# Weight casts of a state-space and feed-forward kernel: one bulk cast by DMA against 288 chunks cast on GpSimd between the scan's steps

## The chip, the cores and the metric

One Trainium2 chip, all 8 cores. Each core runs the same program on 2 of the 16 sequences and shares nothing with the others. The metric is the device time of the slowest core in microseconds.

## What is computed

```python
def ssm(x, A, B, C, D, gamma, beta):        # D_MODEL 1024, D_STATE 128
    xB = jnp.einsum('bsd,nd->bsn', x, B)
    def step(state, xb_t):
        state = jnp.tanh(state @ A.T + xb_t)
        return (state, state)
    _, states = jax.lax.scan(step, init, jnp.swapaxes(xB, 0, 1))
    y = jnp.einsum('bsn,dn->bsd', states, C) + D * x + x
    return layernorm(y) * gamma + beta

def ffn(x, w1, s1, w2, s2, h1, sh1, h2, sh2, w3, s3):   # 1024 -> 4096 -> 4096 -> 4096 -> 1024
    h = silu((x @ w1.T) * s1) * ((x @ w2.T) * s2)
    h = gelu((h @ h1.T) * sh1)
    h = gelu((h @ h2.T) * sh2)
    return (h @ w3.T) * s3

xn = layernorm(x)                            # x is (16, 2048, 1024) f32
out = x + ssm(xn, ...) + ffn(xn, ...)
```

The weights of the feed-forward part are f32 in memory: w1 and w2 16 MB each, h1 and h2 64 MB each, w3 16 MB. The kernel multiplies in bf16, so every core writes a bf16 copy of all of them to memory of its own (w1b, w2b, h1b, h2b, w3b) and reads those copies, once for each of its 8 token tiles.

## The kernel before, in words

Each engine has one list of instructions that it works through in the order in which the Python code emits them. `wait(eng, sem, val)` puts a wait into an engine's list, `op` an instruction that raises a semaphore when it is done, and `dop` a DMA, with a wait in front of it for the DMA before it on the same semaphore. A DMA that is emitted for "sync" stands in SP's list, one for "gpsimd" in POOL's. Whatever stands in a list behind a wait, waits too.

**Start.** SP loads ten constants one after the other (L201 to L210, all on the semaphore cld), and VectorE starts when the tenth is there (L211). SP then loads three rows that TensorE and VectorE spread over the partitions (L228 to L243). POOL meanwhile issues three DMAs that cast h1, h2 and w3 as a whole from f32 memory to bf16 memory (L251), and then the loads of x (L281).

**Phase 1, the loop of L276.** 32 blocks of 128 tokens: load x on POOL's queue (L281), layer norm (L285 to L305), transpose (L318), multiply by B (L335), keep the product in xB. Behind each block come two chunks of w1 or w2 (emit_w12cast): SP loads 128x1024 f32 into one of two slots of wcin (L262), VectorE casts it into wcout (L268), SP waits for the cast and stores the slot (L272).

**The scan, L730.** NBURN + 512 = 560 steps, n = 0 to 559. The two sequences of a core are cut into four pieces each, which run side by side as 8 columns; 48 steps of run-in stand ahead of each piece. A step is a chain over three engines: TensorE's 128x8 matmul (L735), VectorE's addition of xB (L738), ScalarE's tanh (L741), and the next step needs its result.

**Work put between the steps.** The feed-forward part of token tile 0 is a chain of generators, prefix_gen. From step 96 on, every second step calls `next(PFX)`, which emits the next piece of it on all engines. The first 8 pieces are gen_a (L420): load x on POOL's queue (L427), normalise on VectorE (L433), transpose (L445). The next 64 are gen_l1 (L462): for each m of 32, SP loads a slice of w1b and of w2b into l1ring (L503, L506), and TensorE does 8 matmuls of 128x512 for each (L520, L526). So the loads for m are emitted at step n = 112 + 4m. Then comes gen_h (L542), once for h1 and once for h2: for each m one load of 1 MB into hring (L565) and 32 matmuls (L576), in four pieces of 8; its load for m is emitted at step n = 240 + 8m. What is left when the scan ends is emitted behind it. The pieces stand in TensorE's and VectorE's lists between the steps, so a piece that waits holds up the scan.

**After the scan** come the ssm output's statistics (emit_x2, emit_p2), and then phase 2: w3 of tile 0, and tiles 1 to 7 with all their layers.

The first use of the bf16 copies waits for the casts: L500 and L501 for all of w1 and w2, L563 for h1 and for h2, L625 for w3.

Of the kernel before, what the change touches and what calls it, by code (L numbers as in the profile page):

```python
# [28 lines left out]
def _build(debug=False, ntile=NTILE, ncores=8, p3sub=7, inj_start=96, inj_every=2):  # L29
# [9 lines left out]
    w1t_d = nc.dram_tensor("w1t", [32, 128, 1024], F32, kind="ExternalInput").ap()  # L39
# [53 lines left out]
    def dop(eng, fn, sem):  # L93
        wait(eng, sem, sem.n)
        return op(eng, fn, sem, 16)
# [35 lines left out]
    with es:  # L131
# [113 lines left out]
            gset("rowbuf", (cmm, cmm.n))  # L245
        CV0_ALL = cv0.n

        CSEM = {"h1": clC, "h2": clD, "w3": cv}
        for nm_, s_, d_ in (("h1", h1t_d, h1b_d), ("h2", h2t_d, h2b_d),
                            ("w3", w3t_d, w3b_d)):  # L250
            op("gpsimd", lambda e, ss=s_, dd=d_: e.dma_start(dd, ss), CSEM[nm_], 16)  # L251

        def emit_w12cast(u):
            w_src = w1t_d if u < 32 else w2t_d
            w_dst = w1b_d if u < 32 else w2b_d
            mm_ = u % 32
            slot = u % 2
            ssem = cs if u < 32 else csB
            wait("sync", cv0, CV0_CONSTS)
            wait("sync", cl, u - 1)  # L260
            ldn = dop("sync", lambda e, s=w_src[mm_],
                      d=wcin[:, slot * 1024:(slot + 1) * 1024]: e.dma_start(d, s),  # L262
                      wlc1 if slot == 0 else wlc2)
            wait("vector", wlc1 if slot == 0 else wlc2, ldn)
            if u >= 2:
                wait("vector", cs if (u - 2) < 32 else csB,
                     ((u - 2) + 1) * 16 if (u - 2) < 32 else ((u - 2) - 32 + 1) * 16)
            cn = op("vector", lambda e, sl=slot: e.tensor_copy(  # L268
                wcout[:, sl * 1024:(sl + 1) * 1024],
                wcin[:, sl * 1024:(sl + 1) * 1024]), cl)  # L270
            wait("sync", cl, cn)
            dop("sync", lambda e, d=w_dst[mm_], sl=slot: e.dma_start(  # L272
                d, wcout[:, sl * 1024:(sl + 1) * 1024]), ssem)


        for i in range(32):  # L276
            j, b = i // 2, i % 2
            c = b * 16 + j
            slot = i % 2
            gwait("gpsimd", ("xrb", slot))  # L280
            ldn = dop("gpsimd", lambda e, bb_=b, r0=j * 128, sl=slot: e.dma_start(  # L281
                xrb[:, sl * DM:(sl + 1) * DM], x_d[bb_, r0:r0 + 128, :]), x0)
            wait("vector", x0, ldn)
            gwait("vector", "bnb")
            op("vector", lambda e, sl=slot: e.bn_stats(  # L285
                bnb[:, 0:6], xrb[:, sl * DM:sl * DM + 512]), v0)
            sn2 = op("vector", lambda e, sl=slot: e.bn_stats(
                bnb[:, 6:12], xrb[:, sl * DM + 512:(sl + 1) * DM]), v0)
            wait("vector", v0, sn2)
            an = op("vector", lambda e, cc=c: e.bn_aggr(  # L290
                muvar[:, 2 * cc:2 * cc + 2], bnb[:]), v0)
            gset("bnb", (v0, an))
            wait("scalar", v0, an)
            wait("scalar", cv0, 1)
            gwait("scalar", ("sqt", slot))
            qn = op("scalar", lambda e, cc=c, sl=slot: e.activation(
                sqtmp[:, sl:sl + 1], muvar[:, 2 * cc + 1:2 * cc + 2], AF.Sqrt,
                bias=eps_s[:]), sc0)
            wait("vector", sc0, qn)
            rn = op("vector", lambda e, cc=c, sl=slot: e.reciprocal(  # L300
                rstd[:, cc:cc + 1], sqtmp[:, sl:sl + 1]), v0b)
            gset(("sqt", slot), (v0b, rn))
            wait("vector", v0b, rn)
            gwait("vector", ("xn_tm", slot))
            tn = op("vector", lambda e, sl=slot, cc=c: e.tensor_scalar(  # L305
                xn_tm[:, sl * DM:(sl + 1) * DM], xrb[:, sl * DM:(sl + 1) * DM],
                muvar[:, 2 * cc:2 * cc + 1], rstd[:, cc:cc + 1],
                op0=OP.subtract, op1=OP.mult), v1)
            gset(("xrb", slot), (v1, tn))
            wait("tensor", v1, tn)  # L310
            if i == 0:
                wait("tensor", cld, 160)
                wait("tensor", cv0, CV0_CONSTS)
            gwait("tensor", "pA01")
            for k in range(8):
                bank = pA if k < 4 else pA2
                cc0 = (k % 4) * 128
                op("tensor", lambda e, bk=bank, c0=cc0, sl=slot, kk=k: e.transpose(  # L318
                    bk[:, c0:c0 + 128],
                    xn_tm[:, sl * DM + kk * 128:sl * DM + (kk + 1) * 128],  # L320
                    eye_s[:]), mmT if k == 7 else None)
            gset(("xn_tm", slot), (mmT, mmT.n))
            wait("vector", mmT, mmT.n)
            gwait("vector", "xnbw")
            for k in range(8):
                bank = pA if k < 4 else pA2
                cc0 = (k % 4) * 128
                op("vector", lambda e, bk=bank, c0=cc0, kk=k: e.tensor_copy(
                    xnbw[:, kk * 128:(kk + 1) * 128], bk[:, c0:c0 + 128]),
                    v2 if k == 7 else None)  # L330
            gset("pA01", (v2, v2.n))
            wait("tensor", v2, v2.n)
            gwait("tensor", "pB0")
            for k in range(8):
                op("tensor", lambda e, kk=k: e.matmul(  # L335
                    pB[:, 0:128], btb[:, kk * 128:(kk + 1) * 128],
                    xnbw[:, kk * 128:(kk + 1) * 128],
                    start=(kk == 0), stop=(kk == 7)), mmB if k == 7 else None)
            gset("xnbw", (mmB, mmB.n))
            wait("vector", mmB, mmB.n)  # L340
            op("vector", lambda e, b_=b, jj=j: e.tensor_copy(
                xB[:, xcol(b_, jj * 128):xcol(b_, jj * 128) + 128], pB[:, 0:128]), xb)
            gset("pB0", (xb, xb.n))
            emit_w12cast(2 * i)
            emit_w12cast(2 * i + 1)

        gset("sqtmp", (v0b, v0b.n))

# [113 lines left out]
        def gen_l1(tj):  # L462
# [33 lines left out]
            MML = {}  # L496
            for m in range(32):
                sl1, sl2 = (2 * m) % 4, (2 * m + 1) % 4
                if tj == 0 and m == 0:
                    wait("sync", cs, 32 * 16)  # L500
                    wait("sync", csB, 32 * 16)  # L501
                gwait("sync", ("l1", sl1))
                wna = dop("sync", lambda e, mm_=m, s=sl1: e.dma_start(  # L503
                    l1slot(s), w1b_d[mm_]), wl)
# [37 lines left out]
        def gen_h(tj, lay):  # L542
# [16 lines left out]
            for m in range(32):  # L559
                hs = hring_i[0] % 2  # L560
                hring_i[0] += 1
                if tj == 0 and m == 0:
                    wait("sync", clC if lay == 0 else clD, 16)  # L563
                gwait("sync", ("hr", hs))
                wn = dop("sync", lambda e, mm_=m, s=hs, w=wsrc: e.dma_start(  # L565
                    hslot(s), w[mm_]), wh)
                pg_ = pG if m % 2 == 0 else pH
                kg = "pG" if m % 2 == 0 else "pH"
                wait("tensor", wh, wn)
                if lay == 0 and m == 0:  # L570
                    wait("tensor", vL, LEND[tj])
                if lay == 1 and m == 0:
                    wait("tensor", scH, H1END[tj])
                gwait("tensor", kg)
                for k in range(32):
                    op("tensor", lambda e, p=pg_, s=hs, kk=k, r=rsrc: e.matmul(  # L576
                        p[:, 0:512], hslot(s)[:, kk * 128:(kk + 1) * 128],
                        r[:, kk * 512:(kk + 1) * 512],
                        start=(kk == 0), stop=(kk == 31)),
                        mmH if k == 31 else None)  # L580
                    if k % 8 == 7:
                        if k == 31:
                            MMH[m] = mmH.n
                            gset(("hr", hs), (mmH, mmH.n))
                            pend.append(m)
                            if len(pend) >= 2:
                                gelu(pend.pop(0))
                        yield
# [31 lines left out]
        def emit_w3(tj):  # L620
            for mo in range(8):
                hs = hring_i[0] % 2
                hring_i[0] += 1
                if tj == 0 and mo == 0:
                    wait("sync", cv, 16)  # L625
                gwait("sync", ("hr", hs))
                wn = dop("sync", lambda e, mm_=mo, s=hs: e.dma_start(
                    hslot(s), w3b_d[mm_]), wh)
# [101 lines left out]
        for n in range(NBURN + 512):  # L730
# [9 lines left out]
            wait("scalar", vsc, an)  # L740
            op("scalar", lambda e, ss=s8, off=64 + i: e.activation(  # L741
                stv(off), sctmp[:, ss:ss + 8], AF.Tanh), ac)
            if n >= inj_start and (n - inj_start) % inj_every == 0:
                next(PFX, None)
        for _ in PFX:
            pass
        gset("pE", (vsc, vsc.n))
# [129 lines left out]
```

How the kernel before makes its waits and increments, by code:

```python
    def wait(eng, sem, val):  # L77
        if val <= 0:
            return
        if WAITED[eng].get(sem, 0) >= val:
            return
        WAITED[eng][sem] = val
        em(eng, lambda e, h=sem.h, v=val: e.wait_ge(h, v))
# [1 line left out]
    def op(eng, fn, sem=None, k=1):  # L85
        if sem is not None:
            sem.n += k
            em(eng, lambda e, f=fn, h=sem.h, kk=k: f(e).then_inc(h, kk))
            return sem.n
        em(eng, fn)
        return None
```

## Time and profile before

| | us |
|---|---|
| median of 3 runs | 7635.52 |
| lowest, highest | 7630.47, 7944.97 |
| the profiled execution, slowest core | 7627.31 |
| its span, first to last instruction (core 7) | 7625.8 |
| spans of the 8 cores | 7597.9 to 7625.8 |

A span is the time from the first to the last instruction of a core in the trace; the execution's own time is 1.5 us longer than the longest of them. Engines: PE is TensorE's matmul, PEld its weight load, DVE VectorE, ACT ScalarE, POOL GpSimd, SP the sync engine; a "q" behind a name is that engine's queue of DMA issues. L735 is line 735 of the kernel. Times are microseconds unless marked ns. All rows are of core 7.

### The profile page before, as it was taken

The page shows a single profiled execution, that of the slowest core. Times are in us where ns is not written, and L with a number is a line of the kernel's source. Part 1 is how long each engine was busy: PE and PEld are TensorE (multiplying, and loading weights), DVE is VectorE, ACT ScalarE, POOL GpSimd, SP SyncE. Part 2 cuts the span into 40 slices and gives each one's busy share as a digit, 9 for nine tenths or more (in the row PEclk, how much of TensorE's full clock was granted, in tenths as well). Part 3 has the DMA queues.
Part 4 walks back from the last instruction along what each step waited for, and adds up shares of the span by engine and source line. Part 5 has one row for each costly group of instructions (what it writes and reads, how often), then busy time and mean ns, then how long its engine had stood idle before and what let it go on. Part 6 is the DMA issues. An engine that isn't in the chain of part 4 may idle for free.

```text
span 7625.8 us, 63822 instructions; the slowest of 8 cores (7597.9 to 7625.8 us)
## 1 busy us (share of the span) xinstructions
PE 5351.8 (70%) x24252; PEld 2415.8 (32%) x24252; DVE 1121.3 (15%) x2431; ACT 817.7 (11%) x1621; POOL 371.2 (5%) x263
## 2 busy tenths in 40 slices
PE   0001123667844699869977997799689969986995
PEld 0000111223311244334433443344334424432442
DVE  0001332211055300120022002100300030012001
ACT  0000001222100100010101101100111011001100
POOL 0000000000000200010011001100100020001002
PEclk9999999799976899989988998899899989998997
DMA  9997441122333334334433443344334434433442
GB/s 110 112 111 111 142 145 53 64 91 100 116 110 100 115 139 153 129 115 154 151 120 127 149 154 115 126 151 151 109 138 150 146 104 148 154 128 113 150 153 91
DMA packets 202993, 953.34 MB, mean 125 GB/s; under 512 B 22852, under 2 KB 24133, under 8 KB 126664
## 3 DMA queue, kind: packets, MB, share of 16 engines
q1 hardware_dynamic: 177304, 789.87, 29.7%
q0 software_dynamic: 20784, 142.61, 11.6%
q10 hardware_dynamic: 4608, 16.78, 0.7%
q8 instruction: 201, 3.29, 0.2%
q14 instruction: 96, 0.79, 0.0%
HBM read 991.12 MB, written 109.05 MB: 144 GB/s over the span
## 4 chain that ended last, share of the span: by engine, by line
PE 57%; POOL 4%; DVE 3%; DMA 2%; issue 2%; ACT 0%; SPq 0%; DVEq 0%; POOLq 0%; ACTq 0%
PE pG L576 20%; PE pH L576 20%; PE pA L520 5%; PE pB L526 4%; PE pG L636 3%; PE pH L636 3%; DMA l1ring<-w2b 2%; POOL t1b L393 1%; POOL t2b L396 1%; POOL t1b L399 1%; POOL t2b L381 1%; PE pA L445 1%; DVE xnbt L456 1%; DVE t1b L384 1%; DVE t1b L376 0%
## 5 line engine op out<-in xcount | busy, mean ns | idle before, releaser
L576 PE MATMUL pG<-hbuf,hring 128*128 128x512 bf16 x4096 | 925.5, 383 | 4.6 <-DVE hbuf L490 3.7
L520 PE MATMUL pA<-xnbt,l1ring 128*128 128x512 bf16 x2048 | 569.1, 428 | 494.9 <-DVE hbuf L490 417.6
L576 PE MATMUL pG<-g1buf,hring 128*128 128x512 bf16 x4096 | 909.6, 380 | 8.6 <-ACT g1buf L554 7.8
L576 PE MATMUL pH<-hbuf,hring 128*128 128x512 bf16 x4096 | 912.6, 379 | 2.3 <-issue 0.7
L576 PE MATMUL pH<-g1buf,hring 128*128 128x512 bf16 x4096 | 906.8, 379 | 0.2
L576 PEld LDWEIGHTS pG<-g1buf,hring 128*128 128x128 bf16 x4096 | 399.3, 98 | 491.9 <-issue 15.7
L576 PEld LDWEIGHTS pG<-hbuf,hring 128*128 128x128 bf16 x4096 | 399.4, 99 | 486.2 <-issue 24.8
L576 PEld LDWEIGHTS pH<-g1buf,hring 128*128 128x128 bf16 x4096 | 399.5, 98 | 480.1 <-issue 0.7
L576 PEld LDWEIGHTS pH<-hbuf,hring 128*128 128x128 bf16 x4096 | 395.8, 98 | 472.2 <-issue 4.1
L526 PE MATMUL pB<-xnbt,l1ring 128*128 128x512 bf16 x2048 | 522.7, 401 | 0.0
L644 DVE TENSOR_SCALAR ffn_fm<-pG,w3spk_s 128x512 f32<-128x512 f32 x32 | 24.0, 751 | 3315.6 <-PE pG L636 3315.6
L232 PE MATMUL pG<-rowbuf,ones_s 1*128 1x512 f32 x12 | 12.2, 1122 | 701.7 <-DMA rowbuf<-drow 695.2
L520 PEld LDWEIGHTS pA<-xnbt,l1ring 128*128 128x128 bf16 x2048 | 203.6, 105 | 810.3 <-issue 646.2
L474 ACT ACTIVATE thbuf<-pA,s1h 128x512 f32<-128x512 f32 x256 | 176.4, 689 | 1539.5 <-PE pB L526 1063.6
L735 PE MATMUL pE<-states,atb 128*128 128x8 bf16 x560 | 99.8, 178 | 291.1 <-ACT states L741 291.1
L526 PEld LDWEIGHTS pB<-xnbt,l1ring 128*128 128x128 bf16 x2048 | 208.9, 103 | 264.4 <-issue 64.4
L318 PE MATMUL pA<-eye_s,xn_tm 128*128 128x128 f32 x256 | 62.1, 424 | 303.1 <-DVE xn_tm L305 303.1
L484 DVE SCALAR_TENSOR_TENSOR silubuf<-thbuf,ubuf 128x512 f32<-128x512 f32 x256 | 177.0, 692 | 601.6 <-ACT ubuf L477 601.6
L427 POOL DMA_DIRECT2D xrb<-x x32 | 16.9, 528 | 4502.4 <-DVE xn_tm L433 3306.8
L636 PE MATMUL pG<-hbuf,hring 128*128 128x512 bf16 x1024 | 227.7, 381 | 6.5 <-ACT hbuf L554 6.5
L232 PEld LDWEIGHTS pG<-rowbuf,ones_s 1*128 1x128 f32 x12 | 3.0, 306 | 709.4 <-issue 709.4
L636 PE MATMUL pH<-hbuf,hring 128*128 128x512 bf16 x1024 | 226.2, 379 | 0.0
(90 smaller groups left out, 2602.5 us busy)
## 6 DMA issues: line engine op xcount, KB each, us to landing
hring<-h1b SPq DMA_DIRECT2D x256, 1024.0 KB, 4.9
hring<-h2b SPq DMA_DIRECT2D x256, 1024.0 KB, 4.9
l1ring<-w1b SPq DMA_DIRECT2D x256, 256.0 KB, 2.6
l1ring<-w2b SPq DMA_DIRECT2D x256, 256.0 KB, 2.8
hring<-w3b SPq DMA_DIRECT2D x64, 1024.0 KB, 4.9
xrb<-x POOLq DMA_DIRECT2D x96, 512.0 KB, 4.5
h1b<-h1t POOLq DMA_DIRECT2D x1, 32768.0 KB, 318.0
h2b<-h2t POOLq DMA_DIRECT2D x1, 32768.0 KB, 623.9
```

The costliest lines, as they stand in the source:

```text
L381: t2n = op("gpsimd", lambda e: e.tensor_tensor(t2b[:], t1b[:], d1b[:], op=OP.mult), p7)
L384: yn = op("vector", lambda e, cl_=cloc: e.tensor_tensor(t1b[:], t2b[:], cs_tile[:, cl_ * 1024:(cl_ + 1) * 1024], op=OP.add), v7)
L393: gn = op("gpsimd", lambda e: e.tensor_tensor(t1b[:], t2b[:], gbc[:], op=OP.mult), p7)
L396: an = op("gpsimd", lambda e: e.tensor_tensor(t2b[:], t1b[:], bbc[:], op=OP.add), p7)
L399: s1n = op("gpsimd", lambda e, sl=slot: e.tensor_tensor(t1b[:], t2b[:], xrb4[:, sl * DM:(sl + 1) * DM], op=OP.add), p7)
L474: thn = op("scalar", lambda e, p=pa, g=m, sl=m % 2: e.activation(thbuf[:, sl * 512:(sl + 1) * 512], p[:, 0:512], AF.Tanh, scale=s1h[:, g:g ...
L484: sn = op("vector", lambda e, sl=m % 2: e.scalar_tensor_tensor(silubuf[:], thbuf[:, sl * 512:(sl + 1) * 512], 1.0, ubuf[:], op0=OP.add, op ...
L520: op("tensor", lambda e, p=pa, s=sl1, kk=k: e.matmul(p[:, 0:512], l1slot(s)[:, kk * 128:(kk + 1) * 128], xnbt[:, kk * 512:(kk + 1) * 512], ...
L526: op("tensor", lambda e, p=pb, s=sl2, kk=k: e.matmul(p[:, 0:512], l1slot(s)[:, kk * 128:(kk + 1) * 128], xnbt[:, kk * 512:(kk + 1) * 512], ...
L576: op("tensor", lambda e, p=pg_, s=hs, kk=k, r=rsrc: e.matmul(p[:, 0:512], hslot(s)[:, kk * 128:(kk + 1) * 128], r[:, kk * 512:(kk + 1) * 512],
L636: op("tensor", lambda e, p=pw, s=hs, kk=k: e.matmul(p[:, 0:512], hslot(s)[:, kk * 128:(kk + 1) * 128], hbuf[:, kk * 512:(kk + 1) * 512], s ...
L735: mn = op("tensor", lambda e, bk=bank, off=63 + i: e.matmul(bk[:, 0:8], atb[:], stv(off), start=True, stop=True), smm)
```

## The change

The three bulk casts are taken out of POOL's list. In their place the weights are a list of 352 units of 128x1024 elements: 64 for w1 and w2 (alternating, cast on VectorE, two behind each block of phase 1 as before), then 128 for h1, 128 for h2 and 32 for w3, cast on GpSimd. One of these 288 is emitted behind each scan step, ahead of that step's `next(PFX)`; unit 64 + n belongs to step n. All go through the same two slots of wcin and wcout, and their loads and stores stand in SP's list. Instead of one wait for a whole weight, tile 0 waits for the units of each slice (wunit_gate).

```diff
-        CSEM = {"h1": clC, "h2": clD, "w3": cv}
-        for nm_, s_, d_ in (("h1", h1t_d, h1b_d), ("h2", h2t_d, h2b_d),
-                            ("w3", w3t_d, w3b_d)):
-            op("gpsimd", lambda e, ss=s_, dd=d_: e.dma_start(dd, ss), CSEM[nm_], 16)
-
-        def emit_w12cast(u):
...
+        WUNITS = []
+        for m in range(32):
+            WUNITS.append((w1t_d[m], w1b_d[m], "vector"))
+            WUNITS.append((w2t_d[m], w2b_d[m], "vector"))
+        for m in range(32):
+            for q in range(4):
+                WUNITS.append((h1t_d[m, :, q * 1024:(q + 1) * 1024],
+                               h1b_d[m, :, q * 1024:(q + 1) * 1024], "gpsimd"))
...
+        def emit_wcast(nu):
+            for _ in range(nu):
+                u = wu_i[0]
+                if u >= NWU:
+                    return
+                wu_i[0] += 1
+                wsrc, wdst, ceng = WUNITS[u]
+                slot = u % 2
+                lsem = wlc1 if slot == 0 else wlc2
+                if u >= 2:
+                    s_, v_ = CPN[u - 2]
+                    wait("sync", s_, v_)
+                ldn = dop("sync", lambda e, s=wsrc,
+                          d=wcin[:, slot * 1024:(slot + 1) * 1024]: e.dma_start(d, s),
+                          lsem)
+                csem = cl if ceng == "vector" else clB
+                wait(ceng, lsem, ldn)
+                if u >= 2:
+                    s_, v_ = STN[u - 2]
+                    wait(ceng, s_, v_)
+                cn = op(ceng, lambda e, sl=slot: e.tensor_copy(
+                    wcout[:, sl * 1024:(sl + 1) * 1024],
+                    wcin[:, sl * 1024:(sl + 1) * 1024]), csem)
+                CPN[u] = (csem, cn)
+                wait("sync", csem, cn)
+                ssem = cs if u % 2 == 0 else csB
+                sn = dop("sync", lambda e, d=wdst, sl=slot: e.dma_start(
+                    d, wcout[:, sl * 1024:(sl + 1) * 1024]), ssem)
+                STN[u] = (ssem, sn)
+
+        def wunit_gate(eng, u):
+            assert u in STN, f"weight cast unit {u} not yet emitted"
+            s_, v_ = STN[u]
+            wait(eng, s_, v_)
...
-            emit_w12cast(2 * i)
-            emit_w12cast(2 * i + 1)
+            emit_wcast(2)
...
-                if tj == 0 and m == 0:
-                    wait("sync", cs, 32 * 16)
-                    wait("sync", csB, 32 * 16)
+                if tj == 0:
+                    wunit_gate("sync", 2 * m)
+                    wunit_gate("sync", 2 * m + 1)
...
-                if tj == 0 and m == 0:
-                    wait("sync", clC if lay == 0 else clD, 16)
+                if tj == 0:
+                    wunit_gate("sync", (64 if lay == 0 else 192) + 4 * m + 3)
...
+            emit_wcast(1)
             if n >= inj_start and (n - inj_start) % inj_every == 0:
                 next(PFX, None)
+        emit_wcast(NWU)
         for _ in PFX:
             pass
```

POOL's list from the start to the end of phase 1 and the scan, before. L251 are the bulk casts, L281 the loads of x for phase 1, L427 those of gen_a.

```order
L251 DMA h1b<-h1t 1024x16384
L251 DMA h2b<-h2t 1024x16384
L251 DMA w3b<-w3t 256x16384
L281 DMA xrb<-x 128x1024 x32
L427 DMA xrb<-x 128x1024 x4
L774 UNCONDITIONAL_BRANCH
```

The same stretch after the change, where L309 are phase 1's loads of x, L289 the casts and L454 gen_a's loads of x.

```order
L309 DMA xrb<-x 128x1024 x32
L289 CAST wcout<-wcin 128x1024 x97
L454 DMA xrb<-x 128x1024
L289 CAST wcout<-wcin 128x1024 x4
L454 DMA xrb<-x 128x1024
L289 CAST wcout<-wcin 128x1024 x4
L454 DMA xrb<-x 128x1024
L289 CAST wcout<-wcin 128x1024 x4
L454 DMA xrb<-x 128x1024
L289 CAST wcout<-wcin 128x1024 x179
L803 UNCONDITIONAL_BRANCH
```

The bulk casts are gone from the head of the list, and gen_a's first load of x has moved from directly behind phase 1 to behind 97 casts.

SP's list from the last chunk of phase 1 on, before: L262 and L272 load and store a chunk of w2, L503 and L506 load the slices for m = 0, 1, 2 of gen_l1.

```order
L262 DMA wcin<-w2t 128x1024
L272 DMA w2b<-wcout 128x1024
L503 DMA l1ring<-w1b 128x1024
L506 DMA l1ring<-w2b 128x1024
L503 DMA l1ring<-w1b 128x1024
L506 DMA l1ring<-w2b 128x1024
L503 DMA l1ring<-w1b 128x1024
L506 DMA l1ring<-w2b 128x1024
```

After the change, the end of the 113 units that stand between phase 1 and the loads for m = 0, those loads (L530, L533), and the units up to the loads for m = 1.

```order
L282 DMA wcin<-h1t 128x1024
L295 DMA h1b<-wcout 128x1024
L530 DMA l1ring<-w1b 128x1024
L533 DMA l1ring<-w2b 128x1024
L282 DMA wcin<-h1t 128x1024
L295 DMA h1b<-wcout 128x1024
L282 DMA wcin<-h1t 128x1024
L295 DMA h1b<-wcout 128x1024
L282 DMA wcin<-h1t 128x1024
L295 DMA h1b<-wcout 128x1024
L282 DMA wcin<-h1t 128x1024
L295 DMA h1b<-wcout 128x1024
```

The loads for m = 0 moved from directly behind phase 1 to behind units 64 to 176, and four more units stand ahead of each following pair. A store L295 waits for its unit's cast, and the next load L282 stands behind that store. TensorE's and VectorE's lists from the scan on are in the same order as before.

## Rows read from the trace of the kernel before

**Rows 1.** The page: span and DMA share in 40 equal slices of 191 us
```profile
span 7625.8 us, 63822 instructions; the slowest of 8 cores (7597.9 to 7625.8 us)
...
DMA  9997441122333334334433443344334434433442
```

**Rows 2.** Stretches: engines busy us (instructions), clock, DMA share, GB/s
```profile
0.00:681.00 681.00, 0.00 (x0) 0.00 (x0) 0.00 (x0) 0.00 (x0) 2.95 (x8) 1.00 1.00 111
...
1628.00:7626.00 5998.00, 5000.88 (x22704) 2234.83 (x22704) 827.87 (x1517) 696.73 (x1231) 349.74 (x220) 0.92 0.37 131
```

**Rows 3.** Waits over the whole span: total us, times, longest us
```profile
POOL xrb L281 <- DMA xrb<-x: 697.5, 1, 697.5
...
DVE eps_s L212 <- DMA w3spk_s<-w3spk: 681.1, 1, 681.1
...
PE pE L735 <- ACT states L741: 291.1, 327, 8.2
```

**Rows 4.** Timeline, first 20 us: start us, us, engine, line, op
```profile
1.07 0.39 SPq L201 DMA_DIRECT2D cin<-at  x1
1.55 0.89 POOL L251 DMA_DIRECT2D h1b<-h1t  x1 [0.85 <-POOLq L30]
...
2.92 0.38 SPq L204 DMA_DIRECT2D cin<-bt  x1
```

**Rows 5.** Timeline, 672 to 704 us, end of the first wait
```profile
681.09 0.06 DVE L212 MEMSET eps_s<- 128x1 f32 x1 [681.09 <-DMA w3spk_s<-w3spk]
...
700.42 0.24 SPq L228 DMA_DIRECT2D rowbuf<-grow  x1
...
702.11 2.04 PE L232 MATMUL pG<-rowbuf,ones_s 1*128 1x512 f32 x2 [1.83 <-DMA rowbuf<-grow]
```

**Rows 6.** Timeline, 1176 to 1184 us, end of phase 1
```profile
1176.91 0.22 PE L735 MATMUL pE<-states,atb 128*128 128x8 bf16 x1
...
1183.59 0.33 SPq L272 DMA_DIRECT2D w2b<-wcout  x1
```

**Rows 7.** The scan's matmul (L735) alone, busy us (instructions) from its first on
```profile
1176.80:1273.10 96.30, 16.79 (x96) 10.04 (x96) 1.00 0.07 22
1176.80:1628.20 451.40, 51.90 (x288) 30.75 (x288) 0.88 0.18 59
```

**Rows 8.** Timeline, 900 to 932 us, two weight chunks of phase 1
```profile
901.69 0.38 SPq L262 DMA_DIRECT2D wcin<-w1t  x1
906.79 0.69 DVE L268 CAST wcout<-wcin 128x1024 bf16<-128x1024 f32 x1 [5.65 <-DMA wcin<-w1t]
...
916.89 0.33 SPq L272 DMA_DIRECT2D w1b<-wcout  x1
917.30 0.38 SPq L262 DMA_DIRECT2D wcin<-w1t  x1
921.21 0.69 DVE L268 CAST wcout<-wcin 128x1024 bf16<-128x1024 f32 x1 [4.46 <-DMA wcin<-w1t]
...
922.04 0.33 SPq L272 DMA_DIRECT2D w1b<-wcout  x1
```

**Rows 9.** DMA issues: KB of the destination each, median us to landing
```profile
hring<-h1b SPq DMA_DIRECT2D x256, 1024.0 KB, 4.9
...
l1ring<-w2b SPq DMA_DIRECT2D x256, 256.0 KB, 2.8
...
h1b<-h1t POOLq DMA_DIRECT2D x1, 32768.0 KB, 318.0
...
wcin<-w1t SPq DMA_DIRECT2D x32, 512.0 KB, 3.8
```

**Rows 10.** Groups by line: count, busy us, mean ns
```profile
L268 DVE CAST wcout<-wcin 128x1024 bf16<-128x1024 f32 x64 | 44.1, 689 | 147.5 <-DMA wcin<-w1t 75.1 <-DMA wcin<-w2t 72.4
...
L701 DVE TENSOR_TENSOR t2b<-t1b,d1b 128x1024 f32<-128x1024 f32 x32 | 39.2, 1226 | 3.3
```

**Rows 11.** Group of line L381 on POOL: count, busy us, mean ns
```profile
L381 POOL TENSOR_TENSOR t2b<-t1b,d1b 128x1024 f32<-128x1024 f32 x32 | 74.7, 2333 | 1463.2 <-DVE t1b L376 1463.2
```

More of the change, by code:

```diff
@@ L246, in _build @@
         CV0_ALL = cv0.n
-        CSEM = {"h1": clC, "h2": clD, "w3": cv}
-        for nm_, s_, d_ in (("h1", h1t_d, h1b_d), ("h2", h2t_d, h2b_d),
-                            ("w3", w3t_d, w3b_d)):
-            op("gpsimd", lambda e, ss=s_, dd=d_: e.dma_start(dd, ss), CSEM[nm_], 16)
-        def emit_w12cast(u):
[L254 to L273, printed above, removed]
@@ new lines, in _build @@
+        WUNITS = []
[6 more added lines that the diff above has]
+                               h1b_d[m, :, q * 1024:(q + 1) * 1024], "gpsimd"))
+        for m in range(32):
+            for q in range(4):
+                WUNITS.append((h2t_d[m, :, q * 1024:(q + 1) * 1024],
+                               h2b_d[m, :, q * 1024:(q + 1) * 1024], "gpsimd"))
@@ new lines, in _build @@
+        for mo in range(8):
+            for q in range(4):
+                WUNITS.append((w3t_d[mo, :, q * 1024:(q + 1) * 1024],
+                               w3b_d[mo, :, q * 1024:(q + 1) * 1024], "gpsimd"))
+        NWU = len(WUNITS)
+        CPN = {}
+        STN = {}
+        wu_i = [0]
+        def emit_wcast(nu):
[27 more added lines that the diff above has]
+                STN[u] = (ssem, sn)
@@ L623, in emit_w3 @@
                 hring_i[0] += 1
-                if tj == 0 and mo == 0:
-                    wait("sync", cv, 16)
+                if tj == 0:
+                    wunit_gate("sync", 320 + 4 * mo + 3)
                 gwait("sync", ("hr", hs))
```

## The prediction

> **What bounds the kernel now.** I read the page's slices first. The DMA engines are full in the first three and a half slices of 191 us [rows 1]. The table of stretches says what the engines do meanwhile: nothing. Up to 681 us TensorE, VectorE and ScalarE have no instruction [rows 2]. The waits say why: VectorE's first instruction waits 681.1 us for the last of ten small constants, and POOL's second load of x waits 697.5 us for the first [rows 3]. The timeline's first rows show SP's constants being issued one behind the other from 1.07 us on, the second at 2.92, while POOL issues the bulk cast of h1 at 1.55 [rows 4]; everything after the first constant shares the DMA engines with 144 MB of f32 that are read and 72 MB of bf16 that are written. So before: a dead start of 680 us, in which all of h1, h2 and w3 are cast.
>
> Then phase 1 runs to the scan's first matmul at 1176.91 [rows 6]. The scan's steps are short: 96 in 96.3 us without injected work, and 288 in 451.4 us [rows 7]. From 1628 us on TensorE is busy 5001 of 5998 us [rows 2]; that part of the program isn't touched.
>
> **Term 1, the start.** Without the bulk casts the constants have the DMA engines to themselves. The first, 64 KB, takes 1.85 us from issue to the next one's issue [rows 4]. Those of 512 KB I take at 3.9 us, which is what a chunk takes from its issue at 917.30 to the cast that waits for it at 921.21 [rows 8]; eye, 64 KB, at 1.9; the six small ones at 1.7, which a row of 4 KB takes from its issue at 700.42 to TensorE's start at 702.11 [rows 5]. The sum is 1.07 + 1.85 + 2 x 3.9 + 1.9 + 6 x 1.7 = 22.8 us. VectorE then starts at 23 in place of 681.1 us: **-658 us**. Bounds: if each constant took as long as the biggest, 3.9, it would be 40 us, so -641; it can't be better than -680. What is late next? POOL's first load of x has been there long before.
>
> **Term 2, phase 1.** The same two chunks a block, on the same slots, with the same waits, cast on VectorE; the bulk casts had ended by its start, so it loses no disturbance either. From VectorE's start at 681.1 to 1176.91 it takes 495.8 us, before and after: 0. (w1 and w2 alternate now, which changes only the addresses.) The units for h1 can start when SP has issued the last store of phase 1, at 1183.59 + 0.41 = 1184.0 [rows 6], 7.1 us behind the scan's first matmul.
>
> **Term 3, 288 units in series.** SP's list after the change reads load, store, load, store. A store waits for its unit's cast, and the next unit's load stands behind that store. So the two slots bring no overlap, and a unit costs load + cast + two issues. From the rows of a chunk in phase 1 [rows 8]:
> - issue of the load to the start of the cast: 921.21 - 917.30 = 3.91 us
> - end of the cast (921.21 + 0.69) to the issue of the store at 922.04: 0.14 us
> - issue of a store to that of the next load: 917.30 - 916.89 = 0.41 us
> - the cast itself, now on POOL. The trace has no cast on POOL. Below lies VectorE's cast of the same shape, 0.69 us [rows 10], above POOL's f32 operation with two inputs of the same shape, 2.33 us [rows 11]. On VectorE the cast takes 0.56 of what the two-input operation takes (689 against 1226 ns) [rows 10]; half of 2.33, for one operand in place of two, is 1.17, and 0.56 of it is 1.31. I take **1.17**, an estimate from these rows.
>
> A unit is 3.91 + 1.17 + 0.14 + 0.41 = 5.63 us, and 288 of them take 1621 us.
>
> By the Trainium skill's GPSIMD Engine Reference (section on elementwise cycle accounting) a one-input body with up to two operations runs at about 1.03 cycles an element, or 0.88 us for 1024 at 1.2 GHz, and the unit would cost 5.34 us, 84 us less over 288. No row here shows a one-input operation on POOL; for the two-input one that page of the Trainium skill has 2.6 cycles an element, and the trace's 2.33 us [rows 11] is 2.7, so they agree there.
>
> **What stands behind the units.** SP's list holds the loads for tile 0 between the units: those of gen_l1 for m at step 112 + 4m, behind unit 64 + 112 + 4m, and those of gen_h at step 240 + 8m. Before, SP ran ahead of the scan. Now TensorE's 8 matmuls of m wait for a load that SP reaches only when all units ahead of it are done, and the scan's next matmul stands behind them in TensorE's list. POOL's list is the same story: gen_a's first load of x stands behind 97 casts, and VectorE's L433, in front of the scan's addition, waits for it. So from step 96 to step 288 the scan runs at SP's pace, one unit a step, and not at its own 1 to 2 us. Steps 289 to 559 have no units and go as before.
>
> The other loads in SP's list add to the units. For gen_l1, 32 times: two issues of 0.4 us and 512 KB more on the DMA engines. From 512 to 1024 KB the median landing grows from 3.8 to 4.9 us [rows 9], so 1.1 us: 32 x 1.9 = 61 us. For gen_h, 6 times: one issue and 1 MB, 0.4 + 2.2 = 2.6, so 16 us. Together 77 us; if they are hidden entirely 0, and if they collide worse, twice as much.
>
> **The sum.** At step 288 the next piece of gen_h (m = 6) needs its load, issued behind the last unit and landed after 0.4 + 4.9 us [rows 9]. Counted from the scan's first matmul this is 7 + 1621 + 77 + 5 = 1710 us. Before, that step is reached 451 us after it [rows 7]. So term 3 costs **+1259 us**, and with term 1: -658 + 1259 = **+601 us**. The profiled execution took 7627.3, so 8228; the median of the runs shown is 8 us above it, so **8236 us**. A tenth of a us in the unit is 29 us in the result.
>
> The granted clock averages 0.88 over those 288 steps [rows 7], so TensorE was held back there at times. After the change the injected matmuls have slack of several us each, so nothing is to be gained or lost from the clock in that stretch.
>
> **Bounds.** Everything at its best, with a cast of 0.69 and no collision: 1482 us for the units, 1494 for term 3's stretch, +1043 - 680 = +363, or 7998. With a cast of 2.33 the units cost 1956 us, and the result is 8571; with slow landings on top of it, near 8900.
>
> **Rivals.**
> - POOL's cast is about as quick as VectorE's. For it: one input and a narrow output. Against it: POOL's two-input operation takes 1.9 times VectorE's 1.23. Unit 5.15, result 8228 - 138 + 8 = 8098. Chance 0.20. (The Trainium skill's 0.88 of above would give 8152, between this and the forecast.)
> - POOL's cast costs what its two-input operation costs: unit 6.79, result 8571. The pattern of the row speaks for a price per element of the engine, the missing operand against it. Chance 0.12.
> - The loads come slower than in the clean case, because 8 cores now pull chunks of h1 whose rows lie 16 KB apart, beside their own stores. Phase 1 has such a chunk: issued at 901.69, cast at 906.79, 5.10 us [rows 8]. Were that the rule, 288 x 1.19 = 343 us more, 8579. Against it: 3.9 is the usual one, with the same store in flight. Chance 0.08.
> - **The other side: the units overlap.** If the second slot let a load run beside the cast and the store of the unit before it, a unit would cost only the DMA engines' time. The bulk casts moved the same bytes in 697 us [rows 3], 2.42 us a unit. Then 697 + 77 + 12 - 451 - 658 = -323, or 7312, faster by 4%. It decides at a unit of (451 + 658 - 89) / 288 = 3.54 us: below that the change wins. The load alone takes 3.91, and the order of SP's list puts the store's wait in front of the next load, so this needs an overlap that the list doesn't allow. Chance 0.03.
> - The units cost about 3.5 us and gain and loss cancel. Chance 0.02.
>
> The forecast has 0.55. The range that should hold the time 8 times in 10 goes from 8070, a unit of 5.05 us, to 8500, a unit of 6.55. A measurement of this kernel tells about 2% from no change, 153 us; slower by more than that has 0.95, within it 0.02, faster 0.03.
>
> **What would show it.** In the profile after: VectorE's first instruction at about 23 us; the scan's first matmul near 519; a POOL cast of 1.17 us, 288 times; issues of one unit's load and the next 5.6 us apart; the scan at 0.93 us a step to step 96, then a wait of VectorE for x of some 450 us, then steps that come in bursts at SP's pace; step 288 near 2230 us; steps 289 to the end and phase 2 as long as before. I am wrong if loads are issued less than 4 us apart, if the scan doesn't wait for SP's and POOL's loads, or if phase 2 changes.

## The result and the profile after

The changed kernel takes **8495 us** (median; lowest 8484), the kernel before 7646 (median of the runs beside it). The ratio is **1.112**, 95% interval 1.111 to 1.114: slower. The profiled execution took 8491.02 us, 863.7 us more than that of before. The ratio and all times below are of executions in which no die was held back by more than 1% at a lower clock; some results of the experiments rest on one such execution, others on two to four.

The page of the changed kernel, span and the slices of 212 us:

```profile
span 8489.5 us, 66112 instructions; the slowest of 8 cores (8459.8 to 8489.5 us)
...
PE   2110002222137845799699789969978987997895
...
PEclk9999996555569967899899899989989998998997
DMA  3444444444442333344344334334433433443342
```

The DMA engines no longer start at nine tenths [rows 1]; they sit at four tenths for a quarter of the span, and TensorE is busy for less than three tenths of any slice meanwhile. The table of stretches cut at the scan's first matmul (519) and its last (2878), all engines' busy us and instructions, then clock, DMA share, GB/s:

```profile
0.00:519.00 519.00, 106.42 (x523) 77.93 (x524) 192.10 (x523) 10.71 (x33) 17.24 (x36) 1.00 0.42 130
519.00:2878.00 2359.00, 569.54 (x2389) 232.08 (x2388) 146.99 (x662) 193.01 (x663) 302.52 (x292) 0.79 0.44 123
2878.00:8490.00 5612.00, 4728.34 (x21344) 2115.85 (x21342) 782.74 (x1246) 611.63 (x925) 349.73 (x220) 0.92 0.38 133
```

Before, the same three stretches were 1177, 828 and 5621 us long:

```profile
0.00:1177.00 1177.00, 106.63 (x525) 78.09 (x525) 192.18 (x523) 10.78 (x33) 20.39 (x41) 1.00 0.77 122
1177.00:2005.00 828.00, 514.39 (x2389) 219.58 (x2387) 146.62 (x663) 193.74 (x663) 1.06 (x2) 0.93 0.22 75
2005.00:7626.00 5621.00, 4730.78 (x21343) 2118.09 (x21341) 782.49 (x1245) 613.16 (x925) 349.74 (x220) 0.92 0.38 133
```

So the start gave 658 us, the scan took 1531, and what follows the scan is the same work in the same time. Where the scan lost it, by its own matmul (L762; its busy us and count, clock, DMA share, GB/s):

```profile
519.00:615.00 96.00, 16.80 (x96) 10.04 (x96) 1.00 0.43 122
519.00:1258.00 739.00, 19.89 (x112) 11.90 (x112) 1.00 0.46 122
519.00:2468.00 1949.00, 52.80 (x288) 32.05 (x288) 0.75 0.47 128
2468.00:2880.00 412.00, 47.94 (x272) 26.41 (x272) 0.95 0.28 99
```

96 steps in 96 us as before [rows 7]; step 112 only at 739 us, step 288 at 1949 in place of 451. The waits up to there (us in total, times, longest):

```profile
PE pA L472 <- DVE xn_tm L460: 621.4, 4, 551.3
DVE xn_tm L460 <- DMA xrb<-x: 616.1, 4, 550.1
PE pA L547 <- DMA l1ring<-w2b: 607.5, 32, 23.9
```

VectorE waited 550 us in one piece for gen_a's first x, which stood behind 97 casts on POOL, and TensorE 608 us in 32 pieces for the slices of w1b and w2b. Those stand behind the units in SP's list; the DMA issues show that they are not slow themselves (KB each, median us to landing):

```profile
wcin<-h1t SPq DMA_DIRECT2D x128, 512.0 KB, 4.9
l1ring<-w1b SPq DMA_DIRECT2D x256, 256.0 KB, 2.6
...
wcin<-h2t SPq DMA_DIRECT2D x128, 512.0 KB, 4.9
...
h1b<-wcout SPq DMA_DIRECT2D x128, 256.0 KB, 3.6
...
wcin<-w1t SPq DMA_DIRECT2D x32, 512.0 KB, 3.7
...
w1b<-wcout SPq DMA_DIRECT2D x32, 256.0 KB, 2.2
```

Two slices of 256 KB land in under 3 us as before [rows 9]. But the chunks of h1 and h2 need 4.9 us where those of w1, of the same size, need 3.7, and their stores 3.6 in place of 2.2. POOL's groups give the cast itself (busy, mean ns, idle before it and what ended that):

```profile
L289 POOL CAST wcout<-wcin 128x1024 bf16<-128x1024 f32 x288 | 300.6, 1044 | 1706.1 <-DMA wcin<-h1t 763.0 <-DMA wcin<-h2t 743.5 <-DMA wcin<-w3t 199.6
```

A unit is (300.6 + 1706.1 - 44) / 288 = 6.82 us, the 44 us being POOL's wait before its first cast. The timeline of SP shows it one by one: a load is issued 0.42 us behind the store of the unit before, and the next one 6.2 us later.

```profile
727.46 0.33 SPq L295 DMA_DIRECT2D h1b<-wcout  x1
727.88 0.38 SPq L282 DMA_DIRECT2D wcin<-h1t  x1
733.68 0.33 SPq L295 DMA_DIRECT2D h1b<-wcout  x1
734.10 0.37 SPq L282 DMA_DIRECT2D wcin<-h1t  x1
```

### The profile page after: what moved, and what is told of

Its sections match the earlier page's. It is cut to its first block, busy times and chain, and to the rows that moved or that the text cites. A ratio compares the mean times of both kernels' runs of the same rounds, so it can differ in the third digit from the quotient of the medians.

```text
span 8489.5 us, 66112 instructions; the slowest of 8 cores (8459.8 to 8489.5 us)
## 1 busy us (share of the span) xinstructions
PE 5404.3 (64%) x24252; PEld 2425.9 (29%) x24252; DVE 1121.8 (13%) x2431; ACT 815.3 (10%) x1621; POOL 669.5 (8%) x548
## 2 busy tenths in 40 slices
DMA packets 283604, 1104.53 MB, mean 130 GB/s; under 512 B 32020, under 2 KB 33301, under 8 KB 209560
## 4 chain that ended last, share of the span: by engine, by line
PE 51%; POOL 4%; DVE 3%; DMA 1%; issue 1%; ACT 0%; SPq 0%; DVEq 0%; POOLq 0%; ACTq 0%
PE pG L603 18%; PE pH L603 18%; PE pA L547 5%; PE pB L553 4%; PE pG L663 3%; PE pH L663 3%; DMA l1ring<-w2b 1%; POOL t1b L420 1%; POOL t2b L423 1%; POOL t1b L426 1%; POOL t2b L408 1%; PE pA L472 1%; DVE xnbt L483 1%; DVE t1b L411 0%; DVE t2b L416 0%
## 5 line engine op out<-in xcount | busy, mean ns | idle before, releaser
L547 PE MATMUL pA<-xnbt,l1ring 128*128 128x512 bf16 x2048 | 595.8, 443 | 1086.3 <-DMA l1ring<-w2b 635.6
L603 PE MATMUL pG<-hbuf,hring 128*128 128x512 bf16 x4096 | 930.4, 384 | 137.7 <-DMA hring<-h1b 137.0
L603 PE MATMUL pH<-hbuf,hring 128*128 128x512 bf16 x4096 | 927.8, 383 | 135.1 <-DMA hring<-h1b 133.4
L472 PE MATMUL pA<-eye_s,xn_tm 128*128 128x128 f32 x256 | 57.6, 395 | 693.2 <-DVE xn_tm L460 693.2
L289 POOL CAST wcout<-wcin 128x1024 bf16<-128x1024 f32 x288 | 300.6, 1044 | 1706.1 <-DMA wcin<-h1t 763.0
L768 ACT ACTIVATE states<-sctmp 128x8 bf16<-128x8 f32 x560 | 132.9, 237 | 2159.3 <-DVE sctmp L765 2159.3
L454 POOL DMA_DIRECT2D xrb<-x x32 | 16.9, 528 | 4022.8 <-DVE xn_tm L460 3201.2
L765 DVE TENSOR_TENSOR sctmp<-pE,xB 128x8 f32<-128x8 f32 x560 | 93.3, 167 | 1530.8 <-PE pE L762 1529.0
L762 PE MATMUL pE<-states,atb 128*128 128x8 bf16 x560 | 100.7, 180 | 286.1 <-ACT states L768 286.1
L346 PE MATMUL pA<-eye_s,xn_tm 128*128 128x128 f32 x256 | 62.1, 424 | 306.1 <-DVE xn_tm L333 306.1
```

The lines of the kernel that those rows point to most:

```text
L289: cn = op(ceng, lambda e, sl=slot: e.tensor_copy(wcout[:, sl * 1024:(sl + 1) * 1024], wcin[:, sl * 1024:(sl + 1) * 1024]), csem)
L547: op("tensor", lambda e, p=pa, s=sl1, kk=k: e.matmul(p[:, 0:512], l1slot(s)[:, kk * 128:(kk + 1) * 128], xnbt[:, kk * 512:(kk + 1) * 512], ...
L603: op("tensor", lambda e, p=pg_, s=hs, kk=k, r=rsrc: e.matmul(p[:, 0:512], hslot(s)[:, kk * 128:(kk + 1) * 128], r[:, kk * 512:(kk + 1) * 512],
L762: mn = op("tensor", lambda e, bk=bank, off=63 + i: e.matmul(bk[:, 0:8], atb[:], stv(off), start=True, stop=True), smm)
L765: an = op("vector", lambda e, bk=bank, ss=s8, off=64 + i: e.tensor_tensor(sctmp[:, ss:ss + 8], bk[:, 0:8], xbv(off), op=OP.add), vsc)
L768: op("scalar", lambda e, ss=s8, off=64 + i: e.activation(stv(off), sctmp[:, ss:ss + 8], AF.Tanh), ac)
```

## The experiments

**1. No units.** Is the start worth what was claimed, and are the units all of the loss?

```diff
-            emit_wcast(1)
...
-        emit_wcast(NWU)
...
-            wsrc = h1b_d if lay == 0 else h2b_d
+            wsrc = [w1v[k % 8] for k in range(32)]
```

> The changed kernel without its 288 units; h1, h2 and w3 are not cast at all, and their loads read the bf16 copy of w1 again, which is of the same shape per slice (the output is not the reference's). Theory: the start is worth 658 us and the units are all of the loss, so about 7627 - 658 = 6970 us, and from the scan's first matmul to step 288 some 451 us as before. Rival: something else moved with the change, in phase 1 or behind the scan; then it stays above 7050 us.

Measured 7008 us, in one execution. On core 7, the scan's matmul from its first on, and the stretch behind the scan:

```profile
519.00:970.50 451.50, 52.17 (x290) 30.87 (x290) 0.88 0.18 59
```

```profile
1347.00:6965.00 5618.00, 4726.43 (x21334) 2114.77 (x21331) 781.99 (x1245) 610.65 (x923) 349.73 (x220) 0.92 0.38 133
```

290 steps in 451.5 us, as before [rows 7], and 5618 us behind the scan. The expectation was 6970, 658 below 7627; on this chip the kernel before took 7652, 25 us more, and 7652 - 658 = 6994. The spans of the eight cores lay between 6958 and 7007. The 14 us that are left are not told from noise by one execution. So start and units are the whole of the change, as far as this can be seen.

**2. Contiguous units.** Why 4.9 us for a load that takes 3.7 in phase 1? The cast doesn't care which elements a unit holds, so a unit can be one contiguous piece of the slice.

```diff
+        def flat(d, mm_, q):
+            return d[mm_, 32 * q:32 * (q + 1), :].rearrange(
+                "p (a b) -> (p a) b", b=1024)
...
-                WUNITS.append((h1t_d[m, :, q * 1024:(q + 1) * 1024],
-                               h1b_d[m, :, q * 1024:(q + 1) * 1024], "gpsimd"))
+                WUNITS.append((flat(h1t_d, m, q), flat(h1b_d, m, q), "gpsimd"))
```

> Each of the 288 units now reads and writes one contiguous stretch of memory (512 KB in, 256 KB out) in place of 128 pieces 16 KB (8 KB) apart. Theory A, the pieces' distance makes the load slow: from a load's issue to its cast 3.9 us as in phase 1, a unit about 5.6 us, and 288 x 1.2 = 346 us less than the changed kernel, about 8145 us. Theory B, the load is slow because all cores pull at once with their stores in flight: still 5.1 us, and within 40 us of 8490.

DMA issues, KB and us to landing, and the scan's matmul on core 7:

```profile
wcin<-h1t SPq DMA_DIRECT2D x128, 512.0 KB, 3.8
...
h1b<-wcout SPq DMA_DIRECT2D x128, 256.0 KB, 2.2
```

```profile
519.00:2194.00 1675.00, 52.42 (x288) 31.69 (x288) 0.76 0.47 149
```

The loads are back at 3.8 us and the stores at 2.2, and 288 steps take 1675 us in place of 1949. Theory A holds: with the same bytes, as many packets (283604) and the same eight cores at work, the distance of the pieces was the cause, not the joint load alone; whether the distance costs as much with one core at work wasn't tried. The time was 8246 and 8323 in two executions, above the 8145 expected. In the trace a unit is 5.6 us up to step 95, as expected, but 6.0 beside the injected loads, so the gain is 274 us and not 346. It was run again for its time:

> e1_contig once more, for its time. Its trace had steps 0 to 288 of the scan 274 us shorter than the changed kernel's, so 8490 - 274 = about 8215 us; if the layout's gain were given back elsewhere, 8300 us or more.

8231 and 8266 us, ratio to the kernel before 1.080 (1.070 to 1.090). The second expectation, 8215, was met within 51 us, and no gain of this size is given back elsewhere.

**3. and 4. Which side?** The same edit on one side alone.

```diff
+                WUNITS.append((flat(h1t_d, m, q),
+                               h1b_d[m, :, q * 1024:(q + 1) * 1024], "gpsimd"))
```

> As e1_contig on the read side only: each unit reads one contiguous 512 KB and writes 128 pieces of 2 KB that lie 8 KB apart as in the changed kernel (elements land elsewhere than in the reference). Theory A1, the distance of the pieces that are read slows the load: issue to cast 3.9 us, a unit 5.6 us while no other load is about. Theory A2, the distance of the pieces that are written does it, because the store before it is still in flight for 3.6 us: issue to cast stays near 4.9 us.

> The mirror: reads 128 pieces of 4 KB that lie 16 KB apart, writes one contiguous 256 KB (elements land elsewhere). Theory A1: issue to cast stays near 4.9 us, a unit 6.5 us. Theory A2: 3.9 us, a unit 5.6 us. If both sides share in it, both runs lie between.

First the run that reads contiguously, then the one that writes so:

```profile
wcin<-h1t SPq DMA_DIRECT2D x128, 512.0 KB, 4.4
...
h1b<-wcout SPq DMA_DIRECT2D x128, 256.0 KB, 3.5
```

```profile
wcin<-h1t SPq DMA_DIRECT2D x128, 512.0 KB, 4.3
...
wcin<-h2t SPq DMA_DIRECT2D x128, 512.0 KB, 4.6
...
h1b<-wcout SPq DMA_DIRECT2D x128, 256.0 KB, 2.1
```

Neither theory alone: the load takes 4.4 and 4.3 to 4.6 us, between 3.8 and 4.9, in both. A spread read costs the load 0.5 to 0.7 us, and a spread store costs the load behind it about as much, 0.5 to 0.6. The next load is issued 0.42 us after the store, and a spread store needs 3.5 us in place of 2.1, so it overlaps the load for longer; that this overlap is what slows the load fits the numbers but wasn't tested by itself. The times, 8526 and 8417 us, are one execution each and are not used.

**5. The next load ahead of the store.** This tests the series in SP's list.

```diff
                 CPN[u] = (csem, cn)
-                wait("sync", csem, cn)
...
+                if u >= 65:
+                    store_unit(u - 1)
+                if u < 64:
+                    store_unit(u)
```

> The changed kernel with the next unit's load issued ahead of the wait for this unit's cast and its store, for the 288 units. Theory, the series of load, cast and store in SP's list sets the unit: two loads in flight, a unit of about 4 us in place of 6.8, so about 8490 - 288 x 2.8 = 7680 us. Rival, the memory or the DMA engines set it: the loads get slower in the same measure, a unit stays at 6 us or more, above 8250 us.

7733 and 7803 us where 7680 was expected, ratio 1.015 (1.004 to 1.026). POOL's cast in this run (core 4), and the scan's matmul on core 7:

```profile
L301 POOL CAST wcout<-wcin 128x1024 bf16<-128x1024 f32 x288 | 300.8, 1044 | 922.1 <-DMA wcin<-h1t 415.1 <-DMA wcin<-h2t 411.7 <-DMA wcin<-w3t 95.3
```

```profile
519.00:1708.00 1189.00, 52.67 (x288) 31.75 (x288) 0.77 0.80 210
```

A unit is (300.8 + 922.1 - 44) / 288 = 4.09 us; 4 was expected. A load now takes longer (5.9 us to landing for h1 in place of 4.9), but two are under way at a time. The order of three instructions in SP's list was worth 2.7 us a unit.

**6. Both.** 

> e3_pipe and e1_contig together: the next load ahead of this unit's store, and contiguous units. If latency in series is what a unit costs, two loads in flight with 3.9 us to 5 us each give a unit of about 3.1 us, 288 x 0.9 = 260 us less than e3_pipe, about 7450 us, below the kernel before for the first time. If the DMA engines' throughput is the floor, the unit stays at 3.8 us as in e3_pipe and the time near 7730 us.

```profile
L303 POOL CAST wcout<-wcin 128x1024 bf16<-128x1024 f32 x288 | 302.4, 1050 | 737.6 <-DMA wcin<-h2t 328.8 <-DMA wcin<-h1t 326.8 <-DMA wcin<-w3t 82.0
```

```profile
519.00:1504.00 985.00, 52.85 (x288) 32.06 (x288) 0.80 0.79 255
```

7536 and 7612 us, ratio 0.990 (0.982 to 0.998): about level with the kernel before, with a unit of (302.4 + 737.6 - 44) / 288 = 3.46 us. The prediction had put the point from which the change wins at 3.54. With experiment 5 the runs put it between 3.46 us (ratio 0.990) and 4.09 us (1.015), at about 3.7 on a straight line between them, an estimate. The unit missed its 3.1, and the time its 7450. In the first 96 steps it was 3.09 us (the mean distance of SP's load issues in the trace); beside the injected loads it grew to 3.6; the DMA share over the whole stretch is 0.79.

**7. The same units, other lists.** Tile 0's loads are issued from ACT's list.

```diff
+                qe = "scalar" if tj == 0 else "sync"
                 if tj == 0:
-                    wunit_gate("sync", (64 if lay == 0 else 192) + 4 * m + 3)
-                gwait("sync", ("hr", hs))
-                wn = dop("sync", lambda e, mm_=m, s=hs, w=wsrc: e.dma_start(
+                    wunit_gate(qe, (64 if lay == 0 else 192) + 4 * m + 3)
+                gwait(qe, ("hr", hs))
+                wn = dop(qe, lambda e, mm_=m, s=hs, w=wsrc: e.dma_start(
```

> The changed kernel with all its 288 units as they are, but the loads of tile 0 (x for gen_a, w1b, w2b, h1b, h2b) issued from ACT's list in place of SP's and POOL's. Theory, the loss comes from loads that stand behind units in SP's and POOL's lists: now they wait only for the units that they need, four units or 27 us a slice. Step 240 comes near 560 us behind the scan's first matmul in place of 1626, the scan ends near 1200 in place of 2359, and the last slice of h2 is ready at 256 x 6.7 = 1750 us; in all about 519 + 1760 + 5621 - 262 = 7640 us. Rival, the data itself comes too late whatever the lists' order: above 8300 us.

The scan's matmul on core 7, and three of the waits from 519 to 2300 us:

```profile
519.00:1121.00 602.00, 43.55 (x240) 26.33 (x240) 0.76 0.53 151
519.00:1958.00 1439.00, 101.77 (x559) 60.54 (x559) 0.75 0.54 156
```

```profile
ACT hbuf L584 <- DMA h2b<-wcout: 221.4, 10, 29.5
PE pA L550 <- DMA l1ring<-w2b: 179.9, 32, 7.9
PE pH L607 <- DMA hring<-h1b: 120.3, 16, 8.8
```

7854 us in one execution. The units are as slow as ever, yet step 240 comes at 602 us in place of 1626: the position in the lists was what held gen_a and gen_l1. Order alone was worth 640 us.

The scan still ends at 1439, not 1200, and that isn't late data. Inside the scan no wait of ACT for a unit is longer than 11.3 us, and there are three; what TensorE waits for there are the loads themselves, 5.6 us a slice of w2b (179.9 / 32) and 7.5 us one of h1b (120.3 / 16). ACT issues them only when it comes to them between two tanh, right ahead of their use. The late data shows behind the scan: all ten waits of ACT for units of h2, up to 29.5 us, lie there, and tile 0's last matmul of h2 comes at 2323 us, 368 behind the scan's end in place of 167 in the kernel before. From that matmul on, core 7 takes 5460 us, as before (5455). The expectation had taken 5621 - 262 = 5359 for this last part, which is about 100 of the 210 us by which it was too low; most of the rest is that the slowest core took 70 us more than core 7.

**8. A version that beats both.** The start was lost because the constants queued beside one huge cast. The cast by DMA needs no compute engine, only POOL's issue (0.9 us for that of h1 [rows 4]); it only has to be cut up and started late. From the kernel before:

```diff
-            op("gpsimd", lambda e, ss=s_, dd=d_: e.dma_start(dd, ss), CSEM[nm_], 16)
+        def chunk():
+            if CHI[0] < len(CH):
+                ss, dd, sem = CH[CHI[0]]
+                CHI[0] += 1
+                dop("gpsimd", lambda e, s=ss, d=dd: e.dma_start(d, s), sem)
...
+                if tj == 0:
+                    wait("sync", clC if lay == 0 else clD, 16 * (m + 1))
...
+            if n % 7 == 3:
+                wait("gpsimd", ac, n)
+                chunk()
```

> The kernel before, with its three bulk casts cut into 72 DMAs of one slice each, still cast by the DMA, one issued on POOL's queue every seventh step of the scan. Theory: the start is gained (658 us) and a slice needs 697 / 72 = 9.7 us of DMA beside about 9.6 us of scan, so the scan grows by 50 to 250 us, in all 7020 to 7220 us. Rival: every load beside such a cast waits for it, as the constants did at the start, and the scan runs at 10 us a load or worse: above 7350 us.

7123 us twice, within the 7020 to 7220 expected; ratio **0.931** (0.928 to 0.934).

**9. and 10. Where to put the casts.**

```diff
+            if i % 2 == 1:
+                chunk()
...
+            if (n < 96 and n % 5 == 3) or (n >= 96 and n % 12 == 3):
```

> e4_chunkdma with its 72 cast DMAs spread out: 16 behind every second block of phase 1, 19 on every fifth of the first 96 scan steps, the rest on every twelfth. A slice needs 9.7 us of DMA, and a block of phase 1 (14.6 us at a DMA share of 0.45) has 8 us to spare, twelve scan steps 16 us. Theory: the loads of the scan stage are disturbed less, phase 1 grows by at most 50 us, and the time is 7000 to 7100 us. Rival: any such cast stops every other load for its whole 9.7 us, so phase 1 grows by 16 x 9.7 = 155 us and the time is 7150 us or more.

7173, 7177 and 7194 us, ratio 0.938 (0.935 to 0.942). Core 7's stretch up to the scan's first matmul, 601 us where the changed kernel has 519:

```profile
0.00:601.00 601.00, 106.20 (x522) 77.73 (x522) 192.12 (x523) 10.79 (x33) 25.66 (x52) 1.00 0.54 140
```

Nine of these 82 us are the constants' (the first cast was issued at 7.9 us, between them), the rest about 5 us a cast in phase 1. The expectation of at most 50 was wrong and so was its time; the rival's 155 was too much, though its time, 7150 or more, is what came.

```diff
+            if (n < 90 and n % 9 == 3) or (n >= 110 and n % 7 == 5):
```

> e4_chunkdma with the cast DMAs kept off the start of gen_a: one on every ninth of the first 90 steps, none to step 110, then one on every seventh. Phase 1 stays at 496 us. In e5_spread 16 of them cost phase 1 about 100 us, in e4_chunkdma 72 cost the scan about 130. Theory, casts beside the bare scan steps are free and those beside injected loads cost 2 us each: 7080 to 7120 us, at or below e4_chunkdma's 7123. Rival, the total of bytes sets the cost wherever they stand: 7180 us as e5_spread.

> e8_scanonly once more, for an interval against the kernel before: about 7080 us, a ratio of 0.925 to 0.930. Were its four first times a lucky draw, it would lie with e5_spread at 0.9385.

7073, 7079, 7083 and 7173 us at first, then 7082, 7122, 7131 and 7155 with a ratio of 0.931 (0.923 to 0.939). On core 7 of the execution of 7173 us the scan, and its first 288 steps:

```profile
519.00:1437.00 918.00, 100.31 (x559) 58.33 (x559) 0.88 0.80 149
519.00:1004.00 485.00, 52.13 (x288) 31.34 (x288) 0.85 0.67 134
```

The scan takes 918 us in place of 828, at a DMA share of 0.80, so 72 casts cost it 90 us; in the second run cores 4 to 7 have 916 to 924 us. Against the even spacing of experiment 8 no difference is shown, and the interval overlaps that of the spread version too, so which steps are best for the casts stays open. All three beat the changed kernel by 1300 to 1420 us.

## Why the prediction was right or wrong

The forecast was 8236 us, the measured time is 8495, 5 us inside the upper end of the stated range.

**Right: direction and mechanism.** The dead start went, the scan ran at SP's pace from step 96 to 288, and nothing else changed. The terms, in the profiled executions:

| term | predicted | measured |
|---|---|---|
| start: VectorE's first instruction | 23 us, -658 | 25.7 us, -655 |
| phase 1 | 0 | -2.4 |
| first matmul of the scan to that of gen_h's m = 6 | 451 to 1710, +1259 | 451.6 to 1982, +1531 |
| behind it | 0 | -9 |
| sum | +601 | +864 |

In the first term the two constants of 512 KB took 5.4 and 5.7 us to the next issue, not 3.9 (issues at 2.96, 8.39 and 14.10 us). The timeline rows for the first and the third (start us, us, engine, line):

```profile
25.74 0.06 DVE L212 MEMSET eps_s<- 128x1 f32 x1 [25.74 <-DMA w3spk_s<-w3spk]
```

```profile
519.12 0.21 PE L762 MATMUL pE<-states,atb 128*128 128x8 bf16 x1
```

```profile
2501.36 1.87 PE L603 MATMUL pG<-hbuf,hring 128*128 128x512 bf16 x4 [32.94 <-DMA hring<-h1b]
```

**Wrong: the size of the unit in term 3.** The step that failed is "issue of the load to the start of the cast: 3.91 us". It was read from a chunk of w1, which is contiguous, and used for chunks of h1, h2 and w3, which are not. Beside no other load (steps 0 to 95) the unit took 6.56 us in place of 5.63, by the mean of SP's load issues in the trace: load to cast 4.95 (+1.04), cast 1.04 (-0.13). 288 x 0.93 = 268 us is nearly the whole miss of 272; the load alone missed by 300, and the cast, priced too high, gave 37 back. Experiment 2 gives the same from the other side: contiguous, load to cast is 3.95 us in the same steps, as predicted, and the 288 steps take 1675 us, 274 less. The upper end of the range stood for a unit of 6.55 us, so it held this unit and nothing more.

The rival "loads come slower" named the rows' 16 KB distance and priced it at 5.10 us a load, 8579 us in all. It had a chance of 0.08 because the argument against it, "3.9 is the usual one, with the same store in flight", again rested on the contiguous chunks alone. Its price came from such a chunk as well: that 5.10 us lies beside the measured 5.11 (mean of load to cast over all 288 units) is luck. The trace of before had no spread load of this kind to read, so nothing in it made the spread case the unlikely one.

**The cast** was taken at 1.17 us from halving POOL's two-input row, and took 1.04. Both rivals on it fell: 0.69 would have been 101 us less, 2.33 would have been 370 more. By the Trainium skill's GPSIMD Engine Reference (section on elementwise cycle accounting), with about 1.03 cycles an element at 1.2 GHz, an estimate is 0.88 us for 1024 elements before any fixed cost. The trace's 1.04 lies 0.16 above that and 0.13 below the 1.17 taken from the rows.

**Other loads in SP's list** were put at 77 us. The units grew from 6.56 to 6.92 us beside gen_l1 (128 x 0.36 = 46) and to 7.18 beside gen_h (48 x 0.62 = 30): 76 us in all.

**The rival on the other side**, overlapping units, was rightly excluded for this order of the list. Experiments 5 and 6 built the order that it needs: the units then take 4.09 and 3.46 us, and the times, 1.5% above the kernel before and 1% below it, fit the stated break-even of 3.54 but would fit 3.7 better.

## What to carry to other kernels

A load's time is to be read from a load with the same layout on both sides, not from one of the same size: pieces 16 KB apart on the read side and 8 KB on the store side together added 1.1 us to 3.8 here, on a path that ran 288 times. Work "between" the steps of a chain is free only if no list in which the chain's own inputs stand holds it: count what each queue has to finish before it reaches the next needed load. And a bulk DMA at the program's head takes the time of every small load behind it; cut up and started when the constants are in, it cost 90 us in place of 658.

## What was not expected of the hardware

The granted clock was lowest where TensorE worked in short bursts between waits. Stretches of the changed kernel (busy us and counts by engine, then clock, DMA share, GB/s):

```profile
620.00:1070.00 450.00, 0.00 (x0) 0.00 (x0) 0.00 (x0) 0.00 (x0) 71.65 (x69) 1.00 0.46 120
1300.00:2100.00 800.00, 186.78 (x580) 66.31 (x580) 58.03 (x174) 61.55 (x174) 121.73 (x116) 0.58 0.47 133
2512.00:2878.00 366.00, 261.14 (x1332) 113.40 (x1333) 44.39 (x266) 81.92 (x300) 0.00 (x0) 1.00 0.26 95
```

With 187 us of matmul in 800, in bursts between waits, it was 0.58, so most of that time at 1.2 GHz; with 261 us in 366 it was 1.00. TensorE was busy 569.5 us over the scan in place of 514.4 for the same 2389 instructions, but it was waiting for loads there, so this isn't seen in the time; why the bursts were held at the lower level wasn't tried.

The 1.00 of the stretch without a matmul can't be taken at its word. A little later the row still says 1.00, and yet a group of 8 matmuls takes 3.57 us there, and one of the same shape and size 1.89 from 1312 us on:

```profile
1278.00:1311.00 33.00, 10.74 (x28) 3.68 (x29) 0.67 (x4) 0.95 (x4) 5.20 (x5) 1.00 0.42 120
```

```profile
1307.63 3.57 PE L547 MATMUL pA<-xnbt,l1ring 128*128 128x512 bf16 x8 [20.33 <-DMA l1ring<-w2b]
...
1311.99 1.89 PE L553 MATMUL pB<-xnbt,l1ring 128*128 128x512 bf16 x8
```

The trace's first record of the clock is at 1311.3 us; up to there its rows show 1.00 whatever the level was, and only the length of the matmuls tells it. The same goes for the kernel before up to 1304.8 us, and so for the clock's 1.00 over the first 681 us [rows 2] and in the first row of [rows 7].

A spread store slows the load that follows it: with a contiguous read the load took 4.4 us behind a store in pieces 8 KB apart (experiment 3), and 3.8 behind a contiguous one (experiment 2).
